# Order of choosing and ranking token groups in the routing stage of a mixture-of-experts block

## What was changed

It reorders the instruction lists of VectorE and TensorE in the routing stage; no instruction is added or taken away. On VectorE the first group's choose and mark go behind the split of the shared weight and norm(3), and rank(0) from chunk 1 to the beginning of chunk 2. choose(1) and mark(1) go from chunk 1 to chunk 2, and each rank(g) up to g = 3 to the chunk behind the one in which the group was marked. On TensorE rank(0) to rank(3) go behind output, and gates_part(4), the first of group 2, goes one half chunk later.

```diff
--- before.py
+++ after.py
@@ -2802,31 +2802,36 @@
             hidden(0, m)
         stats_part(3)
         turn(4)
+        prepare_biases()
+        hidden(1, 0)
+        split_shared()
+        hidden(1, 1)
+        norm(3)
         choose(0)
         mark(0)
-        prepare_biases()
-        for h in range(1, CHUNKS):
+        turn(5)
+        for m in range(2, KF):
+            hidden(1, m)
+        stats_part(4)
+        output(0)
+        CHOSEN_AT, RANKED_AT = {2: 1, 3: 2, 5: 3, 7: 4}, {(2, 0): 0, (3, 0): 1, (4, 0): 2, (6, 0): 3, (8, 3): 4}
+        for h in range(2, CHUNKS):
             for m in range(KF):
-                if m == 0 and h >= 2 and 2 * h + 2 < CHUNKS:
+                if m == 0 and 2 * h + 2 < CHUNKS:
                     turn(2 * h + 2)
+                if (h, m) in RANKED_AT:
+                    rank(RANKED_AT[h, m])
                 if m == 2 and 2 * h + 3 < CHUNKS:
                     turn(2 * h + 3)
-                if m == 1 and h >= 2 and PT * (h + 2) < TILES:
+                if m == 1 and PT * (h + 2) < TILES:
                     norm(h + 2)
                 hidden(h, m)
-                if m == 1 and h == 1:
-                    rank(0)
-                    split_shared()
-                    norm(3)
                 if m == 2 and PT * (h + 3) < TILES:
                     stats_part(h + 3)
-                if h % 2 == 1 and (h + 1) // 2 < GROUPS:
-                    if m == 2:
-                        choose((h + 1) // 2)
-                    if m == 3:
-                        mark((h + 1) // 2)
-                if m == (1 if h <= 2 else 3) and h % 2 == 0 and h // 2 < GROUPS:
-                    rank(h // 2)
+                if m == 2 and h in CHOSEN_AT:
+                    choose(CHOSEN_AT[h])
+                if m == 3 and h in CHOSEN_AT:
+                    mark(CHOSEN_AT[h])
                 if (h, m) in SPLITS:
                     split(SPLITS[h, m])
                 if (h, m) in FIRST_TILES:
@@ -2934,6 +2939,7 @@
         pe.sem_inc(hid_done, routed.EARLY)
         for r in range(2):
             gates_part(r)
+        RANKED_AFTER = {1: 0, 2: 1, 3: 2, 5: 3}
         for h in range(MID):
             for half in range(2):
                 r = 2 * h + 2 + half
@@ -2942,14 +2948,14 @@
                 for m in range(KF // 2 * half, KF // 2 * (half + 1)):
                     if h >= 1 or m >= routed.EARLY:
                         hidden(h, m)
-                    if (h, m) == (1, 2):
-                        rank(0)
-                if 2 < r <= CHUNKS:
+                if r == FIRST_OF[2] // T + 2:
+                    gates_part(r - 2)
+                if 2 < r <= CHUNKS and r != FIRST_OF[2] // T + 1:
                     gates_part(r - 1)
-                if half == (h + 2) // MID and h % 2 == 0 and h >= 2:
-                    rank(h // 2)
             if h >= 1:
                 output(h - 1, (h - 1) % 2)
+            if h in RANKED_AFTER:
+                rank(RANKED_AFTER[h])
         hidden_late(MID, MID % 2)
         rank(GROUPS - 1)
         output(MID - 1, (MID - 1) % 2)
```

## What the kernel has to compute

```python
xf = x.reshape(-1, D)                                   # layer-normed, 4096 tokens, D = 256
sh = gelu(jnp.einsum('nd,sdh->snh', xf, sw1) + sb1[:, None, :])
shared_out = (jnp.einsum('snh,shd->nd', sh, sw2) + sb2.sum(0)) / S
gates = xf @ router_w + router_b                        # E = 8
topv, topi = jax.lax.top_k(gates, TOP_K)                # TOP_K = 2
probs = jax.nn.softmax(topv, axis=-1)
comb = jnp.einsum('nke,nk->ne', jax.nn.one_hot(topi, E), probs)
h = gelu(jnp.einsum('nd,edh->enh', xf, w1) + b1[:, None, :])
y = jnp.einsum('enh,ehd->end', h, w2) + b2[:, None, :]
moe_out = jnp.einsum('ne,end->nd', comb, y)
return (shared_out + moe_out).reshape(B, L, D)
```

## Where the time went without the edit

| | |
|---|---|
| median of 3 runs | 1122.04 us (1119.69 to 1122.19) |
| the profiled execution, its own time | 1121.7 us |
| its span in the profile | 1119.9 us |
| mean granted TensorE clock | 0.975 of full speed |
| TensorE (PE) busy | 1051.6 us, 94% |
| VectorE (DVE) busy | 876.3 us, 78% |
| ScalarE (ACT) busy | 684.1 us, 61% |
| GpSimd (POOL) busy | 434.4 us, 39% |
| longest line of the chain that ended last outside TensorE | GpSimd L2551, the scatters, 3% of the span |

### One profiled run, no edit

The page is one execution under the profiler, slowest core; times in us unless marked ns, Lnnn a source line. Parts: engine busy times, 40 slices in busy tenths (PEclk is TensorE's granted clock), DMA queues, the critical chain, the costliest instruction groups (busy, mean ns, idle before and its releaser), DMA issues. The chain is left out here.

```text
span 1119.9 us, 27835 instructions
## 1 busy us (share of the span) xinstructions
PE 1051.6 (94%) x9093; PEld 904.0 (81%) x9094; DVE 876.3 (78%) x2128; ACT 684.1 (61%) x1557; POOL 434.4 (39%) x540
## 2 busy tenths in 40 slices
PE   6589988999998799999999889999799999999998
PEld 4266666989887577777777559999799999999998
DVE  8799997866776788888888849887677676765776
ACT  3589995465573476767666655565655565655553
POOL 4278884631211111121211003777466666642000
PEclk9789999999999899999999998999899999999999
DMA  9666631000004454636353306888476565556763
GB/s 306 217 229 220 225 132 58 1 0 0 0 0 91 112 134 90 123 81 123 80 126 69 59 3 239 295 328 287 141 222 181 170 180 169 179 185 205 247 229 133
DMA packets 99576, 164.31 MB, mean 147 GB/s; under 512 B 11885, under 2 KB 72269, under 8 KB 97293
## 3 DMA queue, kind: packets, MB, share of 16 engines
q1 hardware_dynamic: 92348, 144.45, 44.5%
q0 software_dynamic: 6480, 18.23, 4.4%
q10 hardware_dynamic: 640, 0.27, 0.1%
HBM read 103.41 MB, written 33.44 MB: 122 GB/s over the span
## 5 line engine op out<-in xcount | busy, mean ns | idle before, releaser
L1944 DVE TENSOR_REDUCE c_mx<-d_bank 128x2 f32<-128x512 f32 x256 | 164.4, 685 | 14.1 <-PE d_bank L2102 13.6
L1858 ACT ACTIVATE c_probs<-c_t 128x512 f32<-128x512 f32 x248 | 134.7, 598 | 24.4 <-PE c_t L2128 23.7
L3149 POOL DMA_INDIRECT d_y_rows<-d_z,de_to_row x71 | 91.0, 1281 | 75.8 <-DVE d_z L3278 64.4
L3188 ACT ACTIVATE d_g_full<-d_bank,d_e_bias 128x256 f32<-128x256 f32 x128 | 63.4, 495 | 82.5 <-PE d_bank L35 79.8
L1782 POOL CAST c_ct_hi<-c_c_raw 128x512 fp32r<-128x512 f32 x15 | 9.1, 610 | 204.7 <-PE c_misc L35 204.7
L33 PE MATMUL d_bank<-d_w_hi,d_g_hi 128*128 x284 | 81.0, 285 | 1.0 <-DVE d_g_lo L3250 1.0
L34 PE MATMUL d_bank<-d_w_lo,d_g_hi 128*128 x284 | 80.6, 284 | 0.0
L35 PE MATMUL d_bank<-d_w_hi,d_g_lo 128*128 x284 | 80.3, 283 | 0.0
L33 PE MATMUL d_bank<-de_zt_hi,d_e_hi 128*128 128x256 f32 x256 | 74.6, 291 | 0.8 <-DVE de_zt_lo L3065 0.8
L33 PE MATMUL d_bank<-d_s_hi,d_g_hi 128*128 128x256 f32 x256 | 74.2, 290 | 1.0 <-DVE d_g_lo L2675 0.9
L34 PE MATMUL d_bank<-d_s_lo,d_g_hi 128*128 128x256 f32 x256 | 73.4, 287 | 0.0
(11 more groups left out here) (462 smaller groups left out, 3688.5 us busy)
## 6 DMA issues: line engine op xcount, KB each, us to landing
d_e_raw<-in_w SPq DMA_DIRECT2D x32, 514.0 KB, 4.0
a_mb<-a_maxima SPq DMA_DIRECT2D x15, 1024.0 KB, 7.8
d_w_hi<-d_zt_kept SPq DMA_DIRECT2D x26, 512.0 KB, 4.0
d_z_in<-d_z_rows SPq DMA_DIRECT2D x32, 272.0 KB, 2.9
c_kt<-c_k_hi SPq DMA_DIRECT2D x64, 128.0 KB, 3.1
c_qt<-c_q_hi SPq DMA_DIRECT2D x64, 128.0 KB, 3.6
d_w_lo<-d_y_rows SPq DMA_DIRECT2D x16, 512.0 KB, 4.7
d_zt_kept<-d_w_hi SPq DMA_DIRECT2D x20, 256.0 KB, 3.6
```

The source lines that it names most:

```text
L1858: act.activation(probs[h % PR][:], t_bank(n, p, k), ACT.Exp).then_inc(exp_done, 1)
L1944: dve.tensor_reduce(mx[n % 2][:, :, k, p:p + 1], s_ps[h % SB], AX.X, ALU.max).then_inc(max_done, 1)
L3149: pool.indirect_dma_start(y_rows, bass.IndirectOffsetOnAxis(ap=to_row[r][:, t:t + 1], axis=0), ys[r % 2][:, t, :], None).then_inc(stored[r ...
```

## Timing with the edit

The edit cost 0.84% of the run time.

The changed kernel took 1130.47 us in the median (1129.15 to 1133.07, 10 runs), the kernel before 1121.91 us in runs beside it (1119.27 to 1123.90, 10 runs). The ratio is 1.0084, with a 95% interval of 1.0070 to 1.0097: slower by about 8.5 us. Two more executions of the changed kernel, outside these ten, took less: the profiled one 1127.46 us (span 1125.7 us), which is 5.8 us above the profiled one of before, and another 1125.15 us. Of these 5.8 us, 1.9 us arose ahead of the routing stage, where the two programs are the same: the first router matmul of the stage starts at 671.34 us in the profile of before and at 673.21 us in that of after; the granted TensorE clock (as a share of 2.4 GHz) averaged 0.66 from 643.21 to 653.21 us after and 1.00 before. So all that follows compares times from that matmul, called the stage's start here.

A forecast was written before the change was run, and what follows sets the result against it. The prediction took GpSimd's scatter run, which begins after rstds(5), to set the time: 1122.0 us plus 1.4 us from that run's later start, with TensorE's delay absorbed, gave about 1123.5 us, between 1120 and 1127.5.

The forecast's parts named there:

- GpSimd's uninterrupted run of scatters sets the join with the experts' stage: GpSimd, 700.67 to 787.22 us: 62 scatters issued without waiting for work set the time; TensorE waits 3.9 us for the rows.
- scatter(0) ahead of rstds(4) in GpSimd's list: GpSimd's list: scatter(0) needs rank(0), so norm(4) starts near 696.1, not 693.72; scatter run and join move by 1.4 us.
- TensorE's own delay would go into its 3.9 us of slack: TensorE at the join: its delay by the idle VectorE was to be absorbed in 3.9 us of slack, adding nothing.
- the 0.76 us wait that the change removes: TensorE at gates_part(4): the change removes this 0.76 us wait, without gain since TensorE is early at the join anyway.
- A faster end, by positions that come early enough: Scatter run: early positions, or faster scatter issue, end it 3 us sooner, giving 1118.5 us; chance of faster 0.15.
- A slower end, up to 1127 us: VectorE before rank(0): waiting 4 us for ScalarE or TensorE passes to the join; chance of over 0.3% slower 0.31.
- 0.1 us from the forecast: VectorE, rank(0): three steps taking 1.7 us come first, so positions are there near 691.1 instead of 684.6 us.

## Review

### Why the prediction was wrong

The measured cause is this: the change puts TensorE's rank matmuls of group 2 right behind output(2), at the end of chunk 3, while VectorE marks group 2 only at that same chunk's end. TensorE takes its list in order, so the whole engine stood 2.7 us for mark(2), with the transposes of one half chunk, two blocks of hidden(4) and a router part in its list behind it; in a kernel where this work stands ahead of the rank, it ran without a wait for 2.8 us. With this one rank put back to the middle of chunk 4, on TensorE and VectorE, and all else as changed, the kernel took 1124.0 us (ratio to the kernel before 0.9990, 0.9968 to 1.0013) instead of 1130.47 us (1.0084, 1.0070 to 1.0097). With only VectorE's ranks of groups 2 and 3 put back and TensorE's left, it took 1129.9 us (1.0054, 1.0036 to 1.0072), and with those of both engines put back 1124.8 us (1.0008, 0.9987 to 1.0029): TensorE's ranks alone make this difference. So the place of TensorE's rank(2) decides nearly the whole loss, given what the change does to the first groups.

Point by point:

- *GpSimd's uninterrupted run of scatters sets the join with the experts' stage, where TensorE waits for the scattered rows.* Right for the kernel before, where TensorE waited 3.9 us for the scattered rows. After the change it no longer held. The last scatter began 2.2 us later than before, counted from the routing stage's first router matmul (the stage's start below), but VectorE's last routing table, which follows TensorE's chunks, came 8.1 us later (111.8 against 103.8 us), and TensorE's longest wait for scattered rows fell to 1.2 us.
- *scatter(0) ahead of rstds(4) in GpSimd's list would leave VectorE idle for some 4.5 us and move the scatter run by 1.4 us.* The mechanism was there: VectorE waited 3.94 us for rstds(4), and norm(4), which needs them, started 1.6 us later than before, counted from the stage's start; the run began 0.6 us later, less than forecast. But it was not the cause of the loss. With rstds(4) put ahead of scatter(0) in the changed kernel, norm(4) started without a wait and the kernel still took 1129.1 us (1.0065 of the kernel before, 1.0041 to 1.0088), as VectorE then waited 3.35 us for ScalarE's copy of what TensorE had transposed late.
- *TensorE's own delay would go into its 3.9 us of slack.* This is the step that failed. The prediction priced no delay of TensorE at all; it counted only the 0.76 us wait that the change removes and took the rest as absorbed. The first groups' part brought a 3.0 us wait at gates_part(4), for positions of group 0 that came 6.5 us later than before (19.6 instead of 13.1 us after the stage's start); by itself, with the ranks of groups 2 and 3 at their old places, this made TensorE 4.6 us late by that last routing table, which the slack nearly covered (1124.8 us, ratio 1.0008, 0.9987 to 1.0029). The rank of group 2 added 2.7 us of wait when the slack was spent, so that it came through to the end, with the slower clock behind it in one profile and not in another.
- *The ranks of the later groups.* The prediction said nothing of where TensorE's rank(2) and rank(3) went. Rank(0) and rank(1) go later on both engines, but rank(2) and rank(3) go earlier on both: VectorE's from the end of chunks 4 and 6 to their beginning, TensorE's from the middle of chunk 4 and the end of chunk 6 to the ends of chunks 3 and 5. VectorE's mark(2) stayed in chunk 3. The trace of before had the price of TensorE's rank(2), in the start of the transposes behind output(2) and in mark(2):

```profile
706.45 0.60 PE L2858 MATMUL d_bank<-ident,dr_z 128*128 128x128 f32 x4
```

```profile
708.82 0.23 DVE L2709 TENSOR_TENSOR dr_both<-dr_pick 128x64 bf16<-128x64 f32 x1
```

A rank at 706.45 us would have had to wait for mark(2), which ended at 709.05 us, so for 2.6 us; 2.7 us were measured.

- *A faster end, by positions that come early enough for the scatter run to end 3 us sooner.* It did not come: the run ended 2.2 us later.
- *A slower end, up to 1127 us, by a further wait of VectorE ahead of rank(0).* The time lay beyond it, and no such wait came: its work ran back to back up to the positions, at 19.7 us from the stage's start, 0.1 us from the forecast.

The low clock goes with a part of the loss. From 690 to 710 us, the 3.0 us wait and what followed it, the granted clock averaged 0.72 and 0.77 of 2.4 GHz in two stretches of 10 us, where the kernel before had 1.00 (but 0.62 from 672 to 681 us). The kernel with the first groups' part alone had the same wait and as low a clock behind it, and lost nearly nothing (1.0008), so that this stretch by itself went into the slack. And in the profile of the kernel with only VectorE's ranks put back, the stretch from 722 to 732 us, behind the rank(2) wait, had 0.69, while in that of the changed kernel the same wait was followed by 1.00.

The Trainium skill, "TensorE: Matmul & The Clock Gate", section "What's actually happening", says that how busy the engine has recently been sets this clock, and that the number of matmuls at the lower level, at a kernel's start, differs from run to run of one kernel. The traces here agree with the first in that the lower level followed the 2.98 us wait; the second is seen here only across kernels, where a 2.7 us wait at the same place was followed by either level.

How much of the median goes with the clock can be estimated from the executions on record. Over 27 executions of the kernel before, a fitted line gives 0.9 us more for each 0.001 less of mean granted clock. These had 0.9733 on average, the ten timed ones of the changed kernel 0.9705, so an estimated 2.5 us of the 8.5 us go with the lower clock; of the 6.1 us of the kernel with only VectorE's ranks put back, the same working (0.9703 against 0.9726 and 0.8 us) gives 1.8 us. The larger part is lost at a like clock. No run varied the clock by itself. The changed kernel's profiled execution had 0.974, above nine of its ten timed ones, which fits its lower time.

Filling a wait is not the same as removing its cause. With gates_part(4) moved still further back, TensorE's 3.0 us wait fell to 1.1 us, but 5.3 us of wait for mark(1) took its place, and the kernel still took 1130.0 us (1.0059, 1.0034 to 1.0084, without one execution of 1423.1 us).

That rank(2) costs more together with the first groups' part than alone agrees with one shared slack, but the sums are only rough: with just the ranks of groups 2 and 3 moved in the kernel before, the time was 3.2 us above it (1.0032, 1.0008 to 1.0056); with just the first groups' part 1.0 us; with both 8.5 us. The intervals of the first two are 0.4 to 0.5% wide, the 8.5 us come from other runs, and 4 us is about what these intervals together allow, so whether both parts cost more than their sum, and why, stays open.

### What to carry to other kernels

When a reordering moves a step on two engines, write down for each engine whether the step went forward or back, and what its partner on the other engine does at that moment: a consumer that its in-order engine reaches before the producer has ended stops the whole engine, however few its instructions (here 0.3 us of matmuls cost 2.7 us of wait and more). Ready work as long as the producer's lag (here 2.8 us) belongs ahead of the consumer. Price slack once: add all delays of the engine that has it, and compare the sum with it, before calling any of them absorbed.

### What the runs showed of the hardware

A single wait of 2.98 us on TensorE, which ended at 693.1 us, was followed by a granted clock of 0.56 on average from 693.21 to 703.21 us. After waits of 2.7 us at TensorE's rank of group 2, the clock was 1.00 in one kernel's profile (717 to 727 us) and 0.69 in another's (722 to 732 us). Executions of the kernel before, with the same instructions, took from 1118.2 us at a mean granted clock of 0.976 to 1129.5 us at 0.969.
